# Attention projections from rounded high and low parts, keys and values in one pass, and new orders on four engines

## The diff under test

ScalarE rounds the inputs of the next sequence (`xTh`) and, once, the weights; GpSimd subtracts to get the inputs' low part (`xTl`), and VectorE that of the weights. Each projection is then three products of rounded parts, high by high, high by low and low by high. Keys and values come out of one product of 256 columns, in two banks that are read together, and both biases come by the product of rank 33, so that the value bias on VectorE is gone. On VectorE the gate product `yT` now stands ahead of the key feature `kf`, and the query feature `qf` behind the mask `kvks`. On TensorE the transposes of `y1` stand between keys/values and queries/gate. On ScalarE the copy of the values stands ahead of the exponential of the keys, and the copy `x1Ts` ahead of the exponential of the queries. On GpSimd `xTl` comes first in a turn. The last two turns are written out rather than looped.

```diff
@@ sync
-                    wait(sp, s_gps, i - 1)
+                    wait(sp, s_xTl, i - 1)
                     sp.dma_start(xTb[:, par, :], xT[bass.ds(i, 1)].rearrange("o p n -> p (o n)")).then_inc(s_xT[par], 16)
@@ gpsimd
                 b, q = i - 1, 1 - par
+                if live(i + 1):
+                    low_inputs(i + 1, q)
                 if live(i):
                     pool.wait_ge(s_xt[par], landed(i, par))
                     wait(pool, s_r, i - 1)
...
-            sweep(pool, attention, LAG)
+            def low_inputs(n, r):
+                pool.wait_ge(s_xTh, n + 1)
+                wait(pool, s_gps, n - 1)
+                pool.tensor_tensor(xTl[:, r], xTb[:, r], xTh[:, r].bitcast(F32), ALU.subtract).then_inc(s_xTl, 1)
+
+            low_inputs(0, 0)
+            sweep(pool, attention, LAG + 2, stop=NB - 2)
@@ scalar
+            act.wait_ge(s_wproj, 16 * NPROJ)
+            act.activation(wkvgh[:, :], wkvg_s[:, :], ACT.Copy).then_inc(s_wh, 1)
+            act.activation(wqh[:, :], wq_s[:, :], ACT.Copy).then_inc(s_wh, 1)
...
+            def high_inputs(n, r):
+                act.wait_ge(s_xT[r], landed(n, r))
+                wait(act, s_gps, n - 1)
+                act.activation(xTh[:, r], xTb[:, r], ACT.Copy).then_inc(s_xTh, 1)
 
             def attention(i, par):
                 b, q = i - 1, 1 - par
+                if live(i + 1):
+                    high_inputs(i + 1, q)
                 if live(i):
-                    wait(act, s_kps, i + 1)
+                    wait(act, s_kvps, i + 1)
                     wait(act, s_kf, i - 1)
-                    act.activation(nk[:, par], psK[:, :].rearrange("p (t d) -> p t d", d=D), ACT.Relu, scale=-1.0).then_inc(s_nk, 1)
+                    act.activation(nk[:, par], psK, ACT.Relu, scale=-1.0).then_inc(s_nk, 1)
+                    wait(act, s_kbps, i - 1)
+                    act.activation(v1[:, par, :, 0:D], psV, ACT.Copy).then_inc(s_v, 1)
                     wait(act, s_nk, i + 1)
                     act.activation(nk[:, par], nk[:, par], ACT.Exp, scale=-1.0).then_inc(s_ek, 1)
@@ vector
+            dve.wait_ge(s_wh, 2)
+            dve.tensor_tensor(wkvgl[:, :], wkvg_s[:, :], wkvgh[:, :].bitcast(F32), ALU.subtract).then_inc(s_wl, 1)
+            dve.tensor_tensor(wql[:, :], wq_s[:, :], wqh[:, :].bitcast(F32), ALU.subtract).then_inc(s_wl, 1)
...
-                if live(i):
-
-                    wait(dve, s_ek, i + 1)
-                    wait(dve, s_kbps, i - 1)
-                    dve.scalar_tensor_tensor(kf[:, par], psK[:, :].rearrange("p (t d) -> p t d", d=D), 1.0, nk[:, par],
-                                             ALU.add, ALU.max).then_inc(s_kf, 1)
                 if live(b):
                     wait(dve, s_gate, b + 1)
                     wait(dve, s_ytps, b + 1)
                     wait(dve, s_ops, b - 1)
                     dve.scalar_tensor_tensor(yT[:, q], gateT_b[:, q], 1.0, psYT, ALU.add, ALU.mult).then_inc(s_yT, 1)
                 if live(i):
+
+                    wait(dve, s_v, i + 1)
+                    wait(dve, s_ek, i + 1)
+                    wait(dve, s_kbps, i - 1)
+                    dve.scalar_tensor_tensor(kf[:, par], psK, 1.0, nk[:, par], ALU.add, ALU.max).then_inc(s_kf, 1)
+                if live(i):
+                    if isinstance(i, int) and i == 0:
+                        dve.wait_ge(s_wattn, 16 * NATTN)
+                    wait(dve, s_kbps, i + 1)
+                    wait(dve, s_ndps, i - 1)
+                    dve.tensor_scalar(kvks[:, par, D:ND], headsel2, kb_kv[:, D:D + 1], None, ALU.mult)
+                    dve.tensor_tensor(kvks[:, par, 0:D], kb_kv[:, 0:D], headmask, ALU.mult).then_inc(s_kvks, 1)
                     wait(dve, s_eq, i + 1)
                     wait(dve, s_ndps, i - 1)
                     dve.scalar_tensor_tensor(qf[:, par], psQ[:, :], q1bias[:, :], nq[:, par], ALU.add, ALU.max).then_inc(s_qf, 1)
-                    if isinstance(i, int) and i == 0:
-                        dve.wait_ge(s_wattn, 16 * NATTN)
-                        dve.tensor_tensor(bv_s[:, :], bv_s[:, :], headmask, ALU.mult).then_inc(s_bv, 1)
-                    wait(dve, s_kbps, i + 1)
-                    wait(dve, s_ndps, i - 1)
-                    wait(dve, s_kvks, i)
-                    dve.tensor_tensor(kvh[:, :], kb_kv[:, 0:D], headmask, ALU.mult).then_inc(s_kvh, 1)
-                    dve.tensor_scalar(kvks[:, par, D:ND], headsel2, kb_kv[:, D:D + 1], None, ALU.mult)
-                    dve.wait_ge(s_bv, 1)
-                    wait(dve, s_kvh, i + 1)
-
-                    dve.scalar_tensor_tensor(kvks[:, par, 0:D], bv_s[:, :], kb_kv[:, D:D + 1], kvh[:, :], ALU.mult, ALU.add).then_inc(s_kvks, 1)
@@ tensor
+            def product(ps, lhs, rhs, first, last):
+
+                pe.matmul(ps, lhs[0], rhs[0], start=first, stop=False)
+                pe.matmul(ps, lhs[0], rhs[1], start=False, stop=False)
+                return pe.matmul(ps, lhs[1], rhs[0], start=False, stop=last)
+
+            def keys_values(par):
+
+                for h in range(2):
+                    pe.matmul(psKV[:, h, :], onespair[:, :], bpair[:, :], start=True, stop=False)
+                    for a in range(2):
+                        chunk = slice((h * 2 + a) * P, (h * 2 + a + 1) * P)
+                        last = product(psKV[:, h, a * 2 * D:(a + 1) * 2 * D], (xTh[:, par, chunk], xTl[:, par, chunk]),
+                                       (wkvgh[:, 0:2 * D], wkvgl[:, 0:2 * D]), False, a == 1)
+                return last
...
-                    project(psK, i, par, 0, True).then_inc(s_kps, 1)
                     wait(pe, s_v, i)
-                    project(psV, i, par, 1).then_inc(s_vps, 1)
-                    wait(pe, s_qf, i)
-                    pe.matmul(psQ[:, :], wq_s[:, :], xTb[:, par], start=True, stop=True).then_inc(s_qps, 1)
-                    wait(pe, s_gate, i)
-                    pe.matmul(psG[:, :], wkvg_s[:, 2 * D:3 * D], xTb[:, par], start=True, stop=True).then_inc(s_gps, 1)
+                    keys_values(par).then_inc(s_kvps, 1)
...
                     last.then_inc(s_ytps, 1)
+                if live(i):
+                    wait(pe, s_qf, i)
+                    product(psQ[:, :], (wqh[:, :], wql[:, :]), (xTh[:, par], xTl[:, par]), True, True).then_inc(s_qps, 1)
+                    wait(pe, s_gate, i)
+                    product(psG[:, :], (wkvgh[:, 2 * D:3 * D], wkvgl[:, 2 * D:3 * D]), (xTh[:, par], xTl[:, par]), True, True).then_inc(s_gps, 1)
```

More of the change, by code:

```diff
@@ L76, in constants, with program @@
     return c
-def program(nc, x, xT, wq, wkvg, wo, bcols, brow, bv, bo, consts, iota, gateT, wsgu, wsd, wgu, wd, out):
+def program(nc, x, xT, wq, wkvg, wo, bcols, brow, bo, consts, iota, gateT, wsgu, wsd, wgu, wd, out):
     with ExitStack() as ctx:
@@ L181, in program @@
         onespair = sb("onespair", [33, P], F32R)
-        bv_s = sb("bv_s", [P, D])
+        with (nc.sbuf_tensor("xTh", [P, 2, SEQ], F32R) as xTh, nc.sbuf_tensor("xTl", [P, 2, SEQ], F32R) as xTl,
+              nc.sbuf_tensor("wkvgh", [P, 3 * D], F32R) as wkvgh, nc.sbuf_tensor("wkvgl", [P, 3 * D], F32R) as wkvgl,
+              nc.sbuf_tensor("wqh", [P, D], F32R) as wqh, nc.sbuf_tensor("wql", [P, D], F32R) as wql):
+            pass
+        sums_more, late_more = sb("sums_more", [P, 2, FT, D]), sb("late_more", [P, FT, D])
         bo_s = sb("bo_s", [P, TPB, D])
@@ L198, in program @@
         nq, qf = at([P, 2, SEQ]), at([P, 2, SEQ])
-        kvh = at([P, D])
         kvks = at([P, 2, D + HEADS])
@@ L251, in program @@
         sums.append(S[:, :, :, :].rearrange("p g c e -> p (g c e)").rearrange("p (t d) -> p t d", d=D))
-        sums_more = sb("sums_more", [P, 2, FT, D])
         sums += [sums_more[:, n] for n in range(2)]
@@ L259, in program @@
             late += [at([P, FT, D]) for _ in range(n)]
-        late.insert(3, sb("late_more", [P, FT, D])[:, :, :])
+        late.insert(3, late_more[:, :, :])
         at = work()
@@ L273, in program @@
         xgTh, xgTl = sb("xgTh", [P, CAP], F32R), sb("xgTl", [P, CAP], F32R)
-        bank = [ctx.enter_context(nc.psum_tensor(f"bank{n}", [P, 512], F32)) for n in range(6)]
+        psKV = ctx.enter_context(nc.psum_tensor("psKV", [P, 2, 512], F32))
+        bank = [psKV[:, n, :] for n in range(2)] + [ctx.enter_context(nc.psum_tensor(f"bank{n}", [P, 512], F32)) for n in range(2, 6)]
         wide = ctx.enter_context(nc.psum_tensor("wide", [P, 2, 512], F32))
-        psK, psV, psG, psQ, psN, psOT = bank
+        psG, psQ, psN, psOT = bank[2:6]
+        psK, psV = (psKV[:, :, :].rearrange("p b (a s d) -> p s (b a) d", a=2, s=2)[:, n] for n in range(2))
         psYT, psKB = wide[:, 0, :], wide[:, 1, :]
@@ L292, in program @@
         s_xt = [sem(f"s_xt{n}") for n in range(2)]
-        s_kps, s_vps, s_qps, s_gps = (sem(n) for n in ("s_kps", "s_vps", "s_qps", "s_gps"))
+        s_kvps, s_qps, s_gps = (sem(n) for n in ("s_kvps", "s_qps", "s_gps"))
```

(50 more changed lines are left out.)

## The computation

```python
q = (x @ wq_w + wq_b).reshape(B, N, H, Hd)
k = (x @ wk_w + wk_b).reshape(B, N, H, Hd)
v = (x @ wv_w + wv_b).reshape(B, N, H, Hd)
gate = jax.nn.sigmoid(x @ wg_w + wg_b)
q = feature_map(q)          # where(x > 0, x + 1, exp(x))
k = feature_map(k)
kv = jnp.einsum('bnhd,bnhe->bhde', k, v)
z = 1.0 / (jnp.einsum('bnhd,bhd->bnh', q, k.sum(axis=1)) + 1e-06)
scores = jnp.einsum('bnhd,bhde,bnh->bnhe', q, kv, z)
out = scores.reshape(B, N, D)
return gate * out @ out_w + out_b
...
x = _layernorm(x + _L0_attn_ref(x, ...), axis=-1)
x = _layernorm(x + _L0_ffn_ref(x, ...), axis=-1)
```

## The kernel as it stood

| what | value |
|---|---|
| median of 3 runs | 679.96 us (676.51 to 681.35) |
| the profiled execution | 681.83 us, span 680.0 us |
| busy share of the span: TensorE, VectorE, ScalarE, GpSimd | 83%, 65%, 42%, 59% |
| busy from 60 to 75 us: TensorE, VectorE, ScalarE, GpSimd | 14.89, 13.52, 9.02, 6.24 us |
| the bias product L1052, one a turn: 13 of them, first and last start | 33.5 us, 141.8 us (9.03 us a turn) |
| first product of the projections | 6.12 us |
| TensorE's granted clock, 30 to 150 us, and over the whole span | 1.00, 0.93 |

### One profiled run, no edit

The page is one execution under the profiler, slowest core; times in us unless marked ns, Lnnn a source line. Parts: engine busy times, 40 slices in busy tenths (PEclk is TensorE's granted clock), DMA queues, the critical chain, the costliest instruction groups (busy, mean ns, idle before and its releaser), DMA issues. The chain is left out here.

```text
span 680.0 us, 10823 instructions
## 1 busy us (share of the span) xinstructions
PE 563.1 (83%) x3464; PEld 461.6 (68%) x3464; DVE 444.0 (65%) x1117; ACT 283.5 (42%) x522; POOL 402.6 (59%) x394
## 2 busy tenths in 40 slices
PE   5999999994889988699999999999999999990000
PEld 4788888873556646588887898778887788880000
DVE  2888988886668885654565555655556565555395
ACT  3455555544667843332433232332323323320065
POOL 1133333322456665757777777777777777867474
PEclk9999999996889998799999999999999999996555
DMA  6132223322999774632334442344449535883765
GB/s 212 48 94 79 76 77 92 93 62 65 140 289 268 233 216 140 169 87 82 110 127 133 132 124 80 116 128 132 132 135 296 162 97 162 207 185 27 166 191 153
DMA packets 137950, 93.80 MB, mean 138 GB/s; under 512 B 23859, under 2 KB 126387, under 8 KB 137909
## 3 DMA queue, kind: packets, MB, share of 16 engines
q1 hardware_dynamic: 125456, 70.13, 37.1%
q0 software_dynamic: 12160, 23.09, 12.5%
q10 hardware_dynamic: 292, 0.07, 0.0%
HBM read 54.46 MB, written 38.80 MB: 137 GB/s over the span
## 5 line engine op out<-in xcount | busy, mean ns | idle before, releaser
L515 POOL DMA_INDIRECT picking<-rows,idx x128 | 122.5, 957 | 38.9 <-issue 38.6
L528 POOL DMA_INDIRECT rows<-work,idx x104 | 103.9, 999 | 43.4 <-issue 28.6
L928 DVE TENSOR_TENSOR hT<-work,bank 128x512 f32<-128x512 f32 x128 | 87.6, 685 | 60.0 <-PE bank L1225 48.6
L1255 PE MATMUL bank<-work,hT 128*128 128x128 f32 x1024 | 119.3, 275 | 0.0
L1255 PEld LDWEIGHTS bank<-work,hT 128*128 128x128 f32 x1024 | 118.0, 192 | 1.3
L664 ACT ACTIVATE work<-bank 128x512 f32<-128x512 f32 x128 | 76.6, 599 | 100.4 <-PE bank L1225 100.1
L1223 PE MATMUL bank<-xgTh,wguh 128*128 128x512 f32 x256 | 103.8, 406 | 17.2 <-DVE hT L928 17.1
L1225 PE MATMUL bank<-xgTh,wgul 128*128 128x512 f32 x256 | 100.5, 393 | 0.0
L1224 PE MATMUL bank<-xgTl,wguh 128*128 128x512 f32 x256 | 100.4, 392 | 0.0
L953 DVE TENSOR_TENSOR xgTl<-bank,xgTh 128x512 fp32r<-128x512 f32 x32 | 22.1, 692 | 79.7 <-ACT xgTh L674 79.7
L1223 PEld LDWEIGHTS bank<-xgTh,wguh 128*128 128x128 f32 x256 | 48.4, 189 | 36.3 <-issue 20.4
(11 more groups left out here) (172 smaller groups left out, 1018.5 us busy)
## 6 DMA issues: line engine op xcount, KB each, us to landing
rows<-zeros SPq DMA_DIRECT2D x24, 512.0 KB, 5.7
rows<-work SPq DMA_DIRECT2D x32, 256.0 KB, 2.4
work<-in_wgu SPq DMA_DIRECT2D x16, 512.0 KB, 3.6
work<-rows SPq DMA_DIRECT2D x16, 512.0 KB, 4.7
work<-in_xT SPq DMA_DIRECT2D x16, 256.0 KB, 2.8
work<-in_x SPq DMA_DIRECT2D x16, 256.0 KB, 3.1
work<-in_wd SPq DMA_DIRECT2D x16, 256.0 KB, 3.5
rows<-X SPq DMA_DIRECT2D x8, 512.0 KB, 5.1
```

The lines of the kernel that those rows point to most:

```text
L515: pool.indirect_dma_start(out=xg[:, e % NXG, a, 0:last - first], out_offset=None, in_=rows[acc_of(e) // 2 if carries(e) else 0], in_offset ...
L528: pool.indirect_dma_start(out=table, out_offset=where, in_=eo[:, e % 2, a, :], in_offset=None, element_offset=at).then_inc(s_scat[acc_of(e ...
L928: dve.tensor_tensor(hT[:, k % IC, part], gg[:, k % 2], psUU[k % 2][:, :], ALU.mult).then_inc(s_h, 1)
L1255: last = pe.matmul(psX[h][:, a * D:(a + 1) * D], hT[:, m, chunk], wd_s[:, q, m, :], start=(m == 0), stop=(m == IC - 1))
```

## A guess before measuring

VectorE was to set the attention turn, at 10.1 us instead of 9.0: 680 plus 15 us over 14 turns plus 3 us of start gives 698, with some absorbed 696 us, 8 times in 10 between 678 and 708.

## Measured

Slower: a run takes 13.3% more time than it did.

The changed kernel takes 770.43 us (median of 4 runs, 768.19 to 773.01), the kernel before in the same comparison 680.65 us: a ratio of 1.133 with a 95% interval of 1.128 to 1.139. It is 90 us slower.

A forecast was written before the change was run, and what follows sets the result against it.

The forecast's parts named there:

- What the change takes off TensorE is real: Attention stage, TensorE: cheaper rounded products would leave it some 8.4 us of work in a turn of 9.0 us.
- The price of the 512-column products: Query and gate products on TensorE: one starts every 0.23 us, so six need 1.4 us instead of 1.7 us.
- Keys, values and bias save about as much: Their products on TensorE would save about as much as queries and gate, which go from 1.7 to 1.4 us.
- VectorE's new order: Attention turn: VectorE idles about 1.25 us awaiting the key-value product; 0.5 and 0.3 us come back, making 9.5 us.
- GpSimd's subtraction beside the normalisation: Inputs' low part, ahead of GpSimd's addition, can hold VectorE up to another 1.27 us a turn; 0.6 taken.
- The start: Ahead of the first product, splitting weights and first inputs through ScalarE, GpSimd and VectorE adds about 3 us.
- Nothing behind attention is shortened: After the attention stage the change saves no time, so the attention and start losses stay in the sum.
- The strongest way to the other side: GpSimd's two operations leave the normalisation's way, giving back 0.95 us: turn 8.6 us, time 674 us; chance 20%.

## Looking back

### Why the forecast of slower was right and its size and cause were not

The main cause of the 90 us is that ScalarE's first operation in a turn became the rounding of the next sequence's inputs, which at that point haven't even been requested. The sync engine issues their transfer behind the store of the normalised rows, at 85.23 us in a turn that began at 80.81, and ScalarE gets them 2.7 us later; relu, value copy and exponential of the present sequence stand behind that in ScalarE's order, the key feature behind them, and TensorE's key-value product behind that. With only this wait put into the kernel before, it took 772.5 us (one execution); with only the inputs issued a turn earlier, the changed kernel took 704.4 us instead of 770.4. The turn grew from 9.02 to 15.36 us. Of these 6.3 us, 1.5 are the clock: in every second turn TensorE stood idle for some 5 us and was then granted 0.50 of its clock, so that turns of 17.4 and 13.4 us alternated; with transposes whose results nobody reads in the gap, the clock stayed at 1.00, each turn took about 13.9 us and the kernel 753.9 us. Another 3.6 us are the late inputs themselves (13.89 us a turn with the transposes, 10.30 with the inputs early). Only the last 1.3 us (10.30 against 9.02) are what the forecast was made of, so slower came true mainly for a reason that it didn't have.

The Trainium skill, in its page "PSUM — Partial Sum Buffer", section "Engine vs sequencer instructions", says that the queues of ScalarE, VectorE and GpSimd are strictly first in, first out. By that rule a relu whose data is ready still waits behind a rounding whose data isn't, and the trace agrees: it shows 7.22 us of waiting ahead of the rounding in a turn in which the keys and values were complete some 4 us before the inputs came.

The steps of the prediction, one by one:

- **The step that failed: no step asked when the inputs arrive.** Behind the start the sum put the new operation on ScalarE at nothing and gave no reason (ScalarE was busy for 9.02 of 15 us), and it never laid its place in ScalarE's order against the time at which the transfer is issued. The timeline before had it: the inputs are issued at 75.09 us, behind the store at 74.16, in a turn that began at 69.76, for the turn that begins at 78.77, while ScalarE starts on the present keys at 71.38. This missing term is 5.1 us a turn with the clock, some 66 us in all. The lines of the kernel before:

```profile
71.38 0.60 ACT L573 ACTIVATE work<-bank 128x512 f32<-128x512 f32 x1 [1.74 <-PE bank L1054]
...
74.16 0.40 SPq L349 DMA_DIRECT2D rows<-work  x1
...
75.09 0.35 SPq L338 DMA_DIRECT2D work<-in_xT  x1
```

- **"What the change takes off TensorE is real", 9.0 to 8.4 us: wrong.** From the first bias product to the transposes, keys and values take 2.57 us (80.81 to 83.38) where they took 2.31 (78.77 to 81.08); queries and gate take 1.47 instead of 1.72 us. Together 4.04 against 4.03 us: nothing saved. The price of the 512-column products was right but for the first of the six (0.33 us, the others 0.23). "Keys, values and bias save about as much" was not worked out: a second bias product costs 0.42 us more. The rounded products of 256 columns start 0.12 us apart, the same as the float32 passes of 128 columns, and 0.22 us pass behind the first one after a bias product, so that 12 of them take 1.73 us where 16 passes took 1.89, which saves less than the bias product costs.
- **VectorE's new order, 1.25 us of new idle time, 0.5 us a turn net: the idle time was right, but it was not what bound the measured kernel.** With the inputs early it shows as 1.32 us; putting the old order back then gave 0.40 us a turn and 5.4 us in all. In the measured kernel VectorE waited there for TensorE too (2.18 us in the turn that began at 80.81); what that cost beside the late inputs, no run shows.
- **GpSimd's subtraction beside the normalisation, up to 1.27 us, half of it taken: right in kind, too small, and absent from the measured kernel.** There both of GpSimd's operations waited for the late inputs and the normalisation took 1.12 us. With the inputs early it took 2.9 to 3.1 us, and with the subtraction moved behind GpSimd's copy about 2.0 us (1.9 to 2.1), which brought the kernel from 704.4 to 690.8 us. The term was 1.0 us a turn, not 0.6.
- **The start, 3 us: too small.** The first product comes 4.1 us later (10.26 instead of 6.12 us) and the third turn 10.4 us later. From 23 to 31 us the granted clock was 0.50 there, where the kernel before had 1.00 in its second turn. With the inputs early and the subtraction behind the copy the clock was 1.00 in that stretch and the third turn came 5.6 us later; with the inputs early alone it was 0.64 and the third turn came 11.2 us later. These are single profiled executions, and how far the clock there differs from one to the next isn't known.
- **"Nothing behind attention is shortened": right.** The first gather is 91.9 us later, the last 91.4 us.
- **The strongest way to the other side, a turn of 8.6 us: wrong.** With GpSimd's operations out of the way, VectorE's old orders and the inputs early the turn is 9.54 us and the time 692.3 us. TensorE is busy for 9.1 us of it, and the key feature waits 1.49 us for ScalarE's copy of the values. Its sum was off as well: 14 turns of 8.6 us give the 674 us only if the 3 us of the start are left out, and 674 is 0.9% under 680, so it doesn't carry the chance of 0.2 for faster by over 1%.

The 696 us of the forecast lie near the 704 us of the kernel whose inputs come in time: it was a forecast of the changed kernel without its largest term. Its turn of 10.1 us lies near the 10.30 us measured there, in part by luck: the term of VectorE's order was put a little too large and that of GpSimd's subtraction too small (0.40 and 0.96 us, each taken away by itself; together that is slightly more than the 1.3 us between 10.30 and 9.02).

With the inputs early and the subtraction moved, the kernel still took 690.8 us, 1.5% more than before (interval 1.0 to 2.1%). In its profiled execution the turns (9.34 instead of 9.02 us, 13 times: 4 us) and the start (5.6 us) put the sixteenth turn 9.7 us later, but the whole execution was only 5.2 us longer (685.2 against 680.0 us), so some of this is won back behind attention and the 9.2 us between the medians isn't taken apart in full. Which operation makes the last 0.3 us of a turn wasn't taken apart; no run undid the projections' products alone.

### What to carry to other kernels

When an operation moves to the head of an engine's turn for the *next* item, follow its input back to the queue that issues the transfer and look up at what time it is issued: an engine with plenty of room still holds back everything that stands behind it in its order. A store that waits for a late result should not stand ahead of a load that is needed early. And work out every product that replaces another from distances between starts, the small accumulating ones too, before calling TensorE's part a gain.

### What the runs showed of the hardware

- A GpSimd operation of 1.27 us on two 128x512 operands in SBUF holds up VectorE's tensor-scalar operations from SBUF to SBUF: four of them take 1.12 us with none beside them, 1.9 to 2.1 us with one and 2.9 to 3.1 us with two. VectorE's operations that read a bank of PSUM and one tensor in SBUF take 0.68 or 0.69 us with and without it. The Trainium skill, in "GPSIMD Engine Reference", section "Specifications", says that GpSimd shares its SBUF interfaces with VectorE and contends with operations of a two-port mode or with two SBUF inputs; these durations agree with it.
- After 5.1 us without work TensorE was granted 0.50 of its clock. It worked at that level through the rest of the turn and the projections of the next one, and behind the pause of 0.53 us that followed these it ran at 1.00 again. 40 transposes of an identity in the gap kept the clock at 1.00 and took 16.6 us off the kernel's time.
- In the attention stage a rounded product with 256 columns and a new weight load started every 0.12 us, and a float32 pass with 128 columns likewise (16 in 1.89 us). The bias product, 33 rows and 512 columns, held the next product off for 0.42 us, where rounded products of 128 rows and 512 columns follow each other every 0.23 us. Why it is longer wasn't tested.
